# First layer of a two-layer adapter kernel: splitting A0 before its rows are copied, and moving the residual between engines

### Which function is being tuned?

```python
# first layer
h = x @ W + b + 2.0 * (x @ A0[slot0]) @ B0[slot0]          # slot0: one adapter for each sequence
x = x + (h * channel_scale)[..., q_perm] @ dequant(qweight).T + bias
# second layer
g = x @ W_gate.T + 0.5 * lora(x, A_gate, B_gate)[slot1]
u = x @ W_up.T + 0.5 * lora(x, A_up, B_up)[slot1]
y = (silu(g) * u) @ W_down.T + 0.5 * lora(silu(g) * u, A_down, B_down)[slot1]
x = x + stream_mix(y)     # RMS norm, 50 Sinkhorn rounds on 4x4, a 128x128 branch product
```

### Which lines change?

All of A0 (32 adapters) is split into halves once, and GpSimd copies the halves' rows for each chunk instead of float32 rows that were split chunk by chunk. ScalarE adds the bias to x in place; VectorE reads the product from PSUM, scales it and adds it to x. GpSimd issues gathers and copies in a new order. The buffers are laid out anew, so that the gather of `bg` no longer waits for the last staged piece. The constants are loaded after the last staged piece, and the fold of B_down moves from the first layer's last chunk into the second layer's first step.

```diff
-        a0r = l0("a0r", [P, 2, B0, KT * RANK], F32)
+        a0f = l0("a0f", [P, SLOTS0, KT * RANK], F32)
+        a0s = l0("a0s", [P, SLOTS0, 2, KT * RANK], F16)
+        a0g = l0("a0g", [P, 2, B0, 2, KT * RANK], F16)
...
+        xs1 = l1("xs1", [P, 2, 2, KT, C1], F16)
...
+        bg = l1("bg", [P, G1, GU], F16)
...
                 def load_consts():
-                    sp.wait_ge(a_lo, 3)
+                    sp.wait_ge(g_ps, KT)
...
                 for k in range(TABLES, 2 * TABLES - STAGES):
                     load_piece(k + STAGES)
-                    if k == TABLES:
-                        load_consts()
+                load_consts()
                 tables_stored(sp)
                 sp.wait_ge(z_ready, 4)
                 sp.wait_ge(ld_small, SMALL * 16)
+                sp.wait_ge(got_a, N0 * B0)
                 gather(sp, 0, (table_ag,))
-                sp.wait_ge(s_lo, 2 * TABLES)
                 gather(sp, 0, (table_bg,), (0, SP_BG))
-                sp.wait_ge(bdp_lo, 1)
-                for q in range(2):
-                    sp.dma_start(b1_tab[8 * q:8 * q + 8, :, :, B1W:B1T]...
...
                     if n == 0:
+                        sp.wait_ge(bdp_lo, 1)
+                        for q in range(2):
+                            sp.dma_start(b1_tab[8 * q:8 * q + 8, :, :, B1W:B1T]...
                         sp.wait_ge(wr_bdp, 2 * 16)
...
-                pool.wait_ge(ld_a0, 16)
+                pool.wait_ge(a_lo, 1)

                 def gather_a(c):
-                    wait(pool, a_lo, c - 2)
+                    wait(pool, a_ps, c - 1)
                     for b in range(B0):
...
-                        pool.tensor_copy(a0_rows(c)[:, b, :], a0f[:, bass.ds(slot, 1), :]
-                                         .rearrange("p s n -> p (s n)")).then_inc(got_a, 1)
+                        pool.tensor_copy(a0g[:, c % 2, b].rearrange("p h n -> p (h n)"),
+                                         a0s[:, bass.ds(slot, 1)].rearrange("p s h n -> p (s h n)")).then_inc(got_a, 1)
...
-                def residual(c, o):
-                    pool.wait_ge(o_up, c * KT + o + 1)
-                    xo = xT[:, o, c * C0:(c + 1) * C0]
-                    pool.tensor_tensor(xo, xo, o_sb[:, (c * KT + o) % 3, :], ALU.add).then_inc(x1, 1)
...
                 gather_b(0)
+                gather_a(2)
                 gather_b(1)
-                gather_a(2)
-                for c in range(N0):
-                    for o in range(KT):
-                        residual(c, o)
-                    if c + 2 < N0:
-                        gather_b(c + 2)
-                    if c == 0:
-                        gather_a(3)
-                    if c == N0 - 2:
-                        tables_stored(pool)
-                        pool.wait_ge(s_lo, 2 * TABLES)
-                        pool.wait_ge(ld_small, SMALL * 16)
-                        gather(pool, 0, (table_bg[:3] + (got_bg_pool,),), (SP_BG, G1))
+                gather_a(3)
+                gather_b(2)
+                gather_b(3)
+                tables_stored(pool)
+                pool.wait_ge(got_a, N0 * B0)
+                pool.wait_ge(ld_small, SMALL * 16)
+                gather(pool, 0, (table_bg[:3] + (got_bg_pool,),), (SP_BG, G1))
...
-                def a0_high(c):
-                    act.wait_ge(got_a, (c + 1) * B0)
-                    wait(act, a_ps, c)
-                    hi(a0g[:, :, 0, :], a0_rows(c), a_hi)
+                def a0_high():
+                    act.wait_ge(ld_a0, 16)
+                    hi(a0s[:, :, 0, :], a0f[:], a_hi)
...
-                def out_up(c, o):
-                    act.wait_ge(o_ps, c * KT + o + 1)
-                    wait(act, x1, c * KT + o - 2)
-                    nc.scalar.activation(o_sb[:, (c * KT + o) % 3, :], ring(2 * KT + c * KT + o), ACT.Identity,
-                                         bias=cvec[:, o:o + 1], scale=INV).then_inc(o_up, 1)
+                def x_bias(c, o):
+                    act.wait_ge(x_lo, c + 1)
+                    xo = xT[:, o, c * C0:(c + 1) * C0]
+                    nc.scalar.activation(xo, xo, ACT.Identity, bias=cvec[:, o:o + 1]).then_inc(x_biased, 1)
...
                 x_high(0)
+                a0_high()
                 piece_high(0)
...
                         act.wait_ge(x1, KT)
-                        tables_stored(act)
+                        act.wait_ge(s_lo, 2 * TABLES)
                         split_x(0, 0)
...
-                        if o == 1 and c + 2 < N0:
-                            if c == 1:
-                                act.wait_ge(ld_const, 4 * 16)
-                                hi(proj16[:, 0], proj[:], proj_hi)
-                                act.wait_ge(ld_bdn, 16)
-                                hi(bdn16[:, 0], bdn[:], bdn_hi)
-                            a0_high(c + 2)
...
                     if c == N0 - 2:
+                        act.wait_ge(ld_const, 4 * 16)
+                        hi(proj16[:, 0], proj[:], proj_hi)
...
+                def residual(c, o):
+                    dve.wait_ge(o_ps, c * KT + o + 1)
+                    dve.wait_ge(x_biased, c * KT + o + 1)
+                    xo = xT[:, o, c * C0:(c + 1) * C0]
+                    nc.vector.scalar_tensor_tensor(xo, ring(2 * KT + c * KT + o), INV, xo, ALU.mult,
+                                                   ALU.add).then_inc(x1, 1)
...
+                a0_low()
                 piece_low(0)
...
                     for n in range(KT):
+                        residual(c, n)
                         if n == 1 and c + 1 < N0:
                             x_a_parts(c + 1)
-                        if n == 1 and c + 2 < N0:
-                            if c == 1:
-                                fold_low()
-                            a0_low(c + 2)
+                        if n == 1 and c == N0 - 1:
+                            take_a(0)
+                            low_a(0)
...
+                fold_low()
...
                     pe.wait_ge(x_lo, c + 1)
-                    pe.wait_ge(a_lo, c + 1)
+                    pe.wait_ge(got_a, (c + 1) * B0)
...
                     for f in range(FT):
                         gate_up(n, par, f)
+                        if first and f == 0:
+                            fold_b_down()
```

More of the change, by code:

```diff
@@ L90, in build @@
         ident16 = sb("ident16", [P, P], F16)
+        mask0 = sb("mask0", [P, 4, RANK], F32)
         mask1 = sb("mask1", [P, 4, RANK], F32)
@@ L122, in build @@
         pick = st("pick", [2 * KT, KT, P], F32)
-        a0x = st("a0x", [P, B0, KT * RANK], F32)
-        mask0 = st("mask0", [P, 4, RANK], F32)
         setup.close()
@@ L146, in build @@
         xs = l0("xs", [P, 2, 2, KT, C0], F16)
-        o_sb = l0("o_sb", [P, 3, C0], F32)
-        a0g = l0("a0g", [P, B0, 2, KT * RANK], F16)
         b0g = l0("b0g", [P, 2, T0, D], F16)
-        a0f = l0("a0f", [P, SLOTS0, KT * RANK], F32)
         t0_f = l0("t0_f", [P, T0 * 4, RANK], F32)
@@ L156, in build @@
         l1 = maker(ctx)
-        bg = l1("bg", [P, G1, GU], F16)
+        xs1 = l1("xs1", [P, 2, 2, KT, C1], F16)
+        ta_f = l1("ta_f", [P, T1 * 2 * 4, RANK], F32)
+        ta_s = l1("ta_s", [P, T1 * 2 * 4, RANK, 4], F16)
+        ta_t = l1("ta_t", [P, 2, T1 * 2, P], F16)
         td_f = l1("td_f", [P, T1 * 4, RANK], F32)
@@ L161, in build @@
         xpre = l1("xpre", [P, T1, P], F32)
-        pad1 = l1("pad1", [P, P], F32)
-        xs1 = l1("xs1", [P, 2, 2, KT, C1], F16)
+        ad = l1("ad", [P, B1 + 2, 2, FT * RANK], F16)
+        prod = l1("prod", [P, 2, C1], F32)
+        lu = l1("lu", [P, T1, 4, 4], F32)
+        bg = l1("bg", [P, G1, GU], F16)
         ag = l1("ag", [P, B1, 2, GUW], F16)
-        ta_f = l1("ta_f", [P, T1 * 2 * 4, RANK], F32)
-        ta_s = l1("ta_s", [P, T1 * 2 * 4, RANK, 4], F16)
-        ta_t = l1("ta_t", [P, 2, T1 * 2, P], F16)
         acts = l1("acts", [P, 2, FT, C1], F16)
         sil = l1("sil", [P, 2, C1], F32)
-        prod = l1("prod", [P, 2, C1], F32)
         y1 = l1("y1", [P, 2, T1, D], F32)
-        ad = l1("ad", [P, B1 + 2, 2, FT * RANK], F16)
         wn16 = l1("wn16", [P, 2, FT * P], F16)
@@ L190, in build @@
         hpp = l1("hpp", [P, T1, 2, 4], F32)
-        lu = l1("lu", [P, T1, 4, 4], F32)
         cmax = l1("cmax", [P, T1, 4], F32)
@@ L289, in build @@
                 sem(n) for n in "x_hi x_lo a_hi a_lo a_ps t_f t_hi t_lo tt_ps tt_sb base_done".split())
-            o_ps, o_up, x1 = (sem(n) for n in "o_ps o_up x1".split())
+            o_ps, x_biased, x1 = (sem(n) for n in "o_ps x_biased x1".split())
             s_hi, s_lo = sem("s_hi"), sem("s_lo")
@@ L318, in staged @@
                 return src.rearrange("p (s n) -> p s n", n=A1W) if k < TABLES and k % 2 == 0 else src
-            def a0_rows(c):
-                return (a0r[:, 0], a0r[:, 1], a0x[:])[c % 3]
             def ring(n):
@@ L327, in folded_bd @@
             def folded_bd():
```

(82 more changed lines are left out.)

### What did one profiled run look like?

One profiled execution on the slowest core, in us unless ns is written; L12 is line 12 of the kernel. 1 busy time (PEld: TensorE's weight loads), 2 busy tenths in 40 slices (PEclk: granted clock), 3 DMA queues, 4 the chain that ended last, 5 costly groups with the idle time before them and its releaser, 6 DMA issues.

```text
span 682.5 us, 17248 instructions
## 1 busy us (share of the span) xinstructions
PE 611.2 (90%) x5412; PEld 434.0 (64%) x5412; DVE 457.1 (67%) x2266; ACT 302.7 (44%) x720; POOL 183.1 (27%) x256
## 2 busy tenths in 40 slices
PE   6998739599999999999989999997999997999718
PEld 2444425389678768768758958955876874465304
DVE  4884558234415107947955983993796798999995
ACT  2466365244433434424324325322442443889517
POOL 5568836424303303203201211320320321000000
PEclk9999678889999999999999999997999999899959
DMA  7878943956622562462372272274236217711102
GB/s 283 327 269 277 354 155 105 236 168 201 168 71 55 117 161 54 109 167 48 83 196 50 67 197 60 62 153 120 56 94 164 59 50 217 283 48 47 47 0 93
DMA packets 72966, 93.34 MB, mean 137 GB/s; under 512 B 43180, under 2 KB 50988, under 8 KB 72756
## 3 DMA queue, kind: packets, MB, share of 16 engines
q1 hardware_dynamic: 64820, 67.26, 33.8%
q0 software_dynamic: 4224, 16.88, 9.8%
q10 hardware_dynamic: 3840, 8.13, 3.5%
HBM read 74.33 MB, written 17.92 MB: 135 GB/s over the span
## 4 chain that ended last, share of the span: by engine, by line
issue 30%; PE 27%; DVE 18%; POOL 7%; DMA 7%; POOLq 5%; ACT 4%; SPq 2%; ACTq 0%; DVEq 0%
PE p_gu L1397 10%; PE p_y L1441 6%; POOL acts L636 4%; DVE sums L1073 4%; DVE inv L1075 4%; DMA bg<-b_tab 4%; DVE hr L1076 3%; PE p_y L1397 3%; POOLq L584 3%; PE p_y L1670 2%; DMA a0f<-in_a 1%; POOL xs L629 1%; PE p_a L1463 1%; SPq L432 1%; DVE tab_out L1202 1%
## 5 line engine op out<-in xcount | busy, mean ns | idle before, releaser
L636 POOL TENSOR_TENSOR acts<-prod,acts 128x256 f16<-128x256 f32 (+1 forms) x88 | 65.3, 743 | 305.9 <-ACT acts L712 305.2
L1441 PE MATMUL p_y<-wd,acts 128*128 128x512 f16 (+1 forms) x528 | 118.1, 379 | 0.0
L1397 PE MATMUL p_gu<-xs,wg 128*128 128x256 f16 (+1 forms) x768 | 97.2, 278 | 15.2 <-DMA bg<-b_tab 7.9
L1076 DVE TENSOR_TENSOR hr<-hr,inv 128x48 f32<-128x48 f32 (+1 forms) x588 | 100.2, 210 | 0.0
L1075 DVE RECIPROCAL inv<-sums 128x12 f32<-128x12 f32 (+1 forms) x588 | 98.0, 208 | 0.0
L1397 PE MATMUL p_gu<-xs,wu 128*128 128x256 f16 (+1 forms) x768 | 97.9, 279 | 0.0
L1073 DVE TENSOR_REDUCE sums<-hr 128x12 f32<-128x48 f32 (+1 forms) x588 | 97.2, 206 | 0.7
L1157 DVE SCALAR_TENSOR_TENSOR prod<-p_gu,sil 128x256 f32<-128x256 f32 x64 | 27.2, 425 | 104.8 <-ACT sil L756 102.1
L1397 PEld LDWEIGHTS p_gu<-xs,wg 128*128 128x128 f16 (+1 forms) x768 | 74.0, 103 | 25.2 <-issue 16.8
L1441 PEld LDWEIGHTS p_y<-wd,acts 128*128 128x128 f16 (+1 forms) x528 | 50.3, 98 | 56.5
L1397 PEld LDWEIGHTS p_gu<-xs,wu 128*128 128x128 f16 (+1 forms) x768 | 73.6, 103 | 7.9
(11 more groups left out here) (195 smaller groups left out, 908.4 us busy)
## 6 DMA issues: line engine op xcount, KB each, us to landing
bg<-b_tab POOLq DMA_DIRECT2D x36, 344.0 KB, 7.7
bg<-b_tab SPq DMA_DIRECT2D x32, 344.0 KB, 6.4
ad<-a_tab SPq DMA_DIRECT2D x64, 88.0 KB, 2.4
ag<-a_tab SPq DMA_DIRECT2D x72, 64.0 KB
bd<-b_tab SPq DMA_DIRECT2D x64, 67.0 KB, 2.3
xT<-in_xT SPq DMA_DIRECT2D x4, 1024.0 KB, 8.6
base_tok<-room SPq DMA_DIRECT2D x14, 256.0 KB, 9.9
stage<-in_b1t SPq DMA_DIRECT2D x4, 816.0 KB, 10.6
```

The costliest lines, as they stand in the source:

```text
L636: pool.tensor_tensor(acts[0:m, 1, f, :], prod[0:m, (par * FT + f) % 2, :], acts[0:m, 0, f, :], ALU.subtract).then_inc(act_lo, 1)
L1076: yield nc.vector.tensor_tensor(h, h, inv[:, tiles].unsqueeze(3 if rows else 2).broadcast_to(shape), ALU.mult)
L1397: nc.tensor.matmul(slot[0:m, tab, :], w[:, sw, i, f * P:f * P + m], xs1[:, par, sx, i, :], start=(k == 0 and i == 0), stop=(k == 2 and i = ...
L1441: nc.tensor.matmul(p_y[:, t, :], acts[0:m, sx, i, t * P:(t + 1) * P], wd[0:m, sw, i, :], start=(i == 0 and k == 0), stop=False)
```

### How long did it take before?

| what | before |
|---|---|
| median of 3 runs | 683.18 us |
| profiled execution, its own time | 684.05 us |
| its span in the profile | 682.5 us |
| mean granted TensorE clock | 0.947 |
| PE busy | 611.2 us (90%) |
| VectorE (DVE) busy | 457.1 us (67%) |
| ScalarE (ACT) busy | 302.7 us (44%) |
| GpSimd (POOL) busy | 183.1 us (27%) |

### What did the forecast say?

TensorE waits in the first layer for rows other engines and DMA queues prepare. 10.6 us off, 9 to 10 back, most of 6.84 off: net about 7 us, second layer near 129 us, 676.5 us, range 668 to 685.

### Did it help?

New time over old: 0.9882, so faster.

The changed kernel took 673.67 us (median of 4 runs, 671.91 to 678.19) against 681.91 us before (the median of four runs, one more than the three of 683.18 us): a ratio of 0.9882, 95% interval 0.9840 to 0.9924. The profiled execution of the changed kernel is the slowest of its four (678.19 us, span 676.6 us).

The account below looks back on a forecast made before the run.

Parts of the forecast that it names:

- idle time behind the constants: First layer: TensorE idles 10.63 us behind the last constant; loading the constants last takes 10.6 us off.
- late B0 rows: First layer: B rows gathered later behind GpSimd's A0 copies give back about 9 to 10 us.
- the second layer's wait for its B rows: Before the second layer: most of TensorE's 6.84 us wait goes, as the gather no longer waits for the staging room.
- the 546 us: Work from the second layer's start at 136.12 us onward, taken as unchanged by the change.
- The constants' stall: First layer: ScalarE stands 13.00 us until the last constant lands; loaded last, ScalarE comes to them a chunk later.
- GpSimd's copies: First layer: 32 copies take about 22 us, first B gather near 53 us; sixteen more take 11 us before the second.
- VectorE had the room: First layer: the sixteen residual additions leave GpSimd, and VectorE has room for them; no time given.
- The way to a slower kernel: Later constants and GpSimd's copies delay the gathers: second layer near 141 us, kernel 688 us; slower by over 1%: 0.13.
- hardly earlier: SyncE reaches the constants later and they push the 11.69 us A gather, which ends hardly earlier than before.

### Why was the prediction right?

Forecast were 676.5 us, 6.7 us less than before: TensorE's 10.6 us of idle time behind the constants gone, 9 to 10 us of that given back by late B0 rows, most of the second layer's wait for its B rows (6.84 us) gone, and so the second layer starting near 129 us instead of 136.12. Measured were 673.67 us. The second layer started at 131.70 us in one profiled execution of the changed kernel (678.19 us) and at 126.76 us in another (670.34 us).

**The main cause: the second layer's B rows come in time.** Before, both halves of their gather waited for the last staged piece and were issued side by side from 118.4 us; TensorE then stood 6.84 us. In the changed kernel GpSimd issues its half at 102.86 us, and the wait is 0.27 us. SyncE's half comes no sooner (121.68 us instead of 118.40, behind the A gather), but it lands sooner. Its issue in the timeline, and its DMAs (KB each, median us from issue to landing), before and after:

```profile
118.40 5.66 SPq L215 DMA_DIRECT2D bg<-b_tab  x4
...
bg<-b_tab SPq DMA_DIRECT2D x4, 344.0 KB, 9.6
```

```profile
121.68 5.65 SPq L212 DMA_DIRECT2D bg<-b_tab  x4
...
bg<-b_tab SPq DMA_DIRECT2D x4, 344.0 KB, 4.0
```

All eight profiled executions (the kernel before, the change, and variants of both) agree: SyncE's half took 8.1 to 9.6 us where the two halves were issued together, in three of them, and 4.0 to 4.3 us where GpSimd's half had gone ahead. So it is GpSimd's earlier half that the new layout buys.

With this part alone made on the old kernel it took 673.61 us, 1.2% less than before, as the whole change did, though the stall for the constants was all there. With the wait for the staged pieces put back into the changed kernel it took 678.77 us, only 0.4% less than before instead of 1.1 to 1.2%: some 4 to 5 of the 8 us were lost (the intervals just touch). That the wait "mostly goes" was right, and it is the larger part of the gain.

**The sum: its terms came out, and three that it lacked took 4.9 us more.** What TensorE's rows show for the execution of 678.19 us, against the kernel before:

| term | forecast | measured |
|---|---|---|
| idle time behind the constants | 10.6 off | 10.6 off |
| late B0 rows | 9 to 10 back | 8.1 back |
| wait for the second layer's B rows | most of 6.84 off | 6.6 off |
| later start with the first chunk's A0 rows | none | 4.1 back |
| constants in the last chunk | none | 3.5 back |
| waits for VectorE's split of x, gone | none | 2.7 off |
| start of the second layer | about 7 sooner | 4.4 sooner |

The 8.1 us are the two waits of 4.09 and 9.50 us less the 0.76 and 4.70 us that TensorE had stood at the same two products before; in the second execution they are 11.2 us. The table's terms add up to 4.2 us. The start of the second layer was therefore forecast 2.7 us too soon for one execution and 2.2 us too late for the other. The prediction took the 546 us from that start on as they were; they became 544.9 and 541.9 us; the 2 us of the clock, below, are in both. That the total came within 3 us of the forecast is partly luck.

**The clock was a term the prediction lacked.** After the wait the first product ran at half speed. Stretches of the two traces (us, busy time and count of PE, PEld, DVE, ACT, POOL, then granted clock, DMA share, GB/s), before and after:

```profile
136.00:139.00 3.00, 2.88 (x17) 2.17 (x18) 0.00 (x0) 0.00 (x0) 0.00 (x0) 0.50 1.07 367
```

```profile
131.40:136.00 4.60, 4.33 (x65) 3.97 (x65) 2.51 (x4) 1.54 (x3) 0.39 (x1) 1.00 0.73 236
```

0.50 is 1.2 GHz and 1.00 is 2.4 GHz: TensorE had stood idle ahead of the first stretch and had worked on ahead of the second. The same twelve products took 2.72 and 1.47 us. The second layer's first step shows what it cost: 57.59 to 57.85 us in the three of the eight profiled executions where TensorE waited for these rows, 55.20 to 55.82 in the five where it did not, even in those where the fold of B_down (0.76 us) had moved into that step. So some 2 us come on top of the 4.4 us by which the second layer starts sooner, a step that the prediction had left unchanged. The Trainium skill ("TensorE: Matmul & The Clock Gate", section "What's actually happening") describes a gate that passes half the clock pulses to an idle array; the rows of this case agree, 0.50 after the wait and 1.00 without one.

**The constants' stall: right that it goes, half right on the rest.** TensorE's 10.63 us of idle time in the second chunk vanished. But in the profiled execution the constants, now loaded last, held ScalarE for 5.49 us and TensorE for 3.46 us before the last chunk; the prediction had ScalarE come to them a chunk later and counted no wait. In a second profiled execution of the same kernel this stall was absent. Alone on the old kernel, late constants took 1.3% off (675.05 us, some 8 to 9 us), so the term was near its forecast of 10.6. Early B rows and late constants together, without the rest of the change, took 1.6% off, less than the 1.2 and 1.3% of the two alone. The changed kernel with its constants put back to the old place was not run, so what they are worth inside it is read from the waits alone.

**GpSimd's copies: the pace was wrong both ways.** The prediction took 32 copies for "about 22 us", from twelve in 8.22 us, and put the first chunk's B0 gather near 53 us; sixteen more, "11 us", were to stand before the second chunk's gather. The copies began at 31.01 us, as forecast, but the 32 lasted until 58.40, which is 27.4 us (the old kernel's own 32 ran from 20.33 to 44.87 us, 24.5 us), and the gather began at 58.85. The next sixteen, right behind that gather's issues, took only 8.0 us (63.61 to 71.62). Copies ahead of the second chunk's gather were thus 35.4 us instead of 33. Of the second wait of 9.50 us, most came after the copies: the last of the four issues of that gather began at 76.94 us, after TensorE had come to stand at 75.6, and its rows landed 8.0 us later, in a stretch (77 to 101 us) with the DMA engines busy 0.98 of the time.

With the B0 gathers moved ahead of the next chunk's copies the waits for B0 rows fell from 13.6 to 5.4 us and the kernel took 669.95 us, so some 4 to 6 us of the change's gain were given back by the order on GpSimd. The kernel with early B rows and late constants, but without the split of all A0, the residual's move and the fold's move, took 670.40 us, against 675.58 us for the changed kernel on that chip. Both comparisons are of a few runs with intervals that overlap.

**VectorE had the room.** Its sixteen additions take 0.687 us each, 10.9 us, where GpSimd needed 26.4. That the residual's move by itself is worth time was not tried. VectorE's own work got shorter. Groups by shape, 60 to 132 us, before and after (busy us, mean ns, then idle time before):

```profile
L1202 DVE SCALAR_TENSOR_TENSOR wu<-stage,wu 128x1376 f16<-128x1376 f32 x4 | 8.5, 2115 | 0.0
```

```profile
L1188 DVE SCALAR_TENSOR_TENSOR wu<-stage,wu 128x1376 f16<-128x1376 f32 x4 | 6.3, 1587 | 1.1 <-ACT wu L793 1.1
L1242 DVE SCALAR_TENSOR_TENSOR xT<-p_o,xT 128x512 f32<-128x512 f32 x16 | 10.9, 687 | 23.5 <-PE p_o L1579 21.7 <-ACT xT L836 1.7
```

The mean of 2115 ns mixes two cases: of the four splits before, two took 2.65 us, each begun while one of GpSimd's additions was running, and two took 1.58 us, each begun ahead of the addition beside it. One of each, with its addition, from the timeline of the kernel before:

```profile
98.33 1.71 POOL L606 TENSOR_TENSOR xT<-xT,o_sb 128x512 f32<-128x512 f32 x1 [0.87 <-ACT o_sb L853]
98.83 2.65 DVE L1202 SCALAR_TENSOR_TENSOR wu<-stage,wu 128x1376 f16<-128x1376 f32 x1
...
110.27 1.58 DVE L1202 SCALAR_TENSOR_TENSOR wu<-stage,wu 128x1376 f16<-128x1376 f32 x1
110.88 2.10 POOL L606 TENSOR_TENSOR xT<-xT,o_sb 128x512 f32<-128x512 f32 x1 [1.09 <-ACT o_sb L853]
```

The Trainium skill ("SBUF — State Buffer", section "SBUF: two separate sides") says that VectorE and GpSimd take one pair of ports in turn when VectorE reads two SBUF inputs and GpSimd reads SBUF. These rows agree: a split is 1.07 us longer when it begins second, and in the changed kernel, without GpSimd's additions, all four take 1.58 to 1.59 us.

**The way to a slower kernel did not come.** It was that late constants and GpSimd's copies both delay the gathers, and the second layer starts near 141 us; it started at 131.70. The A gather ended later, not "hardly earlier": its issue ran from 104.25 for 15.87 us, to 120.1 us instead of 115.0. TensorE waited 0.54 us for it.

What stays open: behind the first step the eight profiled executions differ by up to 5 us (484.2 to 489.1 us) with the same work, so differences of a few us between medians are not told apart here.

### What carries over to other kernels?

Before the next stage's operands are gathered, look at which buffer their room overlies and who reads it last: a new layout that let half of the gather be issued 10 us sooner gave as much alone on the old kernel (1.2%) as the whole change. Two waits in a row were not worth their sum here, and an engine that is taken off one wait (GpSimd from the residual) can be late with the rows of the next; put the gather that is needed first ahead of copies that are needed later. When a pace is taken from a trace, see whether it holds in the other stretches too: copies came every 0.69 us in the twelve in a row, every 0.86 us over the changed kernel's 32, and every 0.50 us right behind gathers. And when a new wait is forecast, subtract the wait that already stands at the same place.

### What did the runs show of the hardware that was not expected?

- The issue of the same small constant (`base`, 12 KB) took SyncE 5.91 us before and 6.02 us with early B rows alone, at 79 to 81 us, but 1.37 us in the changed kernel and 0.52 us with late constants alone, at 97 to 101 us. What held it in the first two is not shown.
- A load of 64 KB took from issue to landing 14.5 us in one execution of the changed kernel and 6.6 us in the other, with GpSimd's gather of the B rows behind it. DMA issues of the two (KB each, us to landing):

```profile
branch<-in_branch SPq DMA_DIRECT2D x1, 64.0 KB, 14.5
```

```profile
branch<-in_branch SPq DMA_DIRECT2D x1, 64.0 KB, 6.6
```

- A copy of one row on GpSimd is busy for 0.24 us (before) or 0.29 us (after), and yet one came only every 0.77 us (24.5 us for 32) and 0.86 us (27.4 us for 32): most of the time lies between the copies, in gaps of 0.3 to 1.6 us. Right behind the issues of a gather they come faster, without such gaps: before, 15 took 2.70 us at 58.06 us; after, 8 took 2.05 us at 63.61. In the chain of the kernel before, the loads of the rows' numbers (POOLq, the line of the index load) run beside the gathers' issues from 47.92 us on, so that these copies may have had their numbers ready; this, and what stretches the gaps, was not tried.
